# A sparsified SwiGLU feed-forward, reordered batch by batch with its output accumulated in PSUM

## Chip, core and metric

The kernel runs on one core of one Trainium2 chip. The metric is the device time of one execution in microseconds, taken as the median of the runs. The four compute engines are named as the profile names them: PE is TensorE (PEld its weight loads), DVE is VectorE, ACT is ScalarE, POOL is GpSimd; SP is the engine whose queue issues the transfers.

## What is computed

Four layers run one after the other on x of 4 batches x 512 tokens x 512 features: a graph attention, a mixture of experts, an attention over a context, and a gated feed-forward. Only the last is touched. Cut to it, the reference is

```python
def _sparsify_2to4(h):
    g = h.reshape(B, S, I // 4, 4)
    _, idx = jax.lax.top_k(jnp.abs(g), 2)
    mask = (pos == idx[..., 0:1]) | (pos == idx[..., 1:2])
    return (g * mask).reshape(B, S, I)

h = silu(xn @ w_gate) * (xn @ w_up)          # xn: layernorm of x; I = 2048
x = x + _sparsify_2to4(h) @ w_down
```

Of every four neighbouring hidden values the two of largest magnitude are kept.

## The kernel before

Every product is made of three passes (`product3`, line 70): each operand is split into a high part that the PE's fast float format holds and a low part, the rest, and hi x lo, lo x hi and hi x hi are summed in PSUM.

**Units of work.** The inner width 2048 is cut into four quarters q of 512, and a quarter into four tiles r of 128, laid out so that the four values that compete in the sparsifier lie in the four tiles at the same place. Work is done in units of one quarter and one batch. For a unit the PE makes gate and up (`pe_gate_up`, line 1411: 4 tiles x 2 x 4 x 3 = 96 matmuls with 512 columns), ACT takes silu of each tile (line 1458), DVE multiplies by up (line 1463), ACT takes magnitudes (line 2193), DVE compares and masks (`keep_two`, lines 2258 to 2289), ACT rounds to the high part (line 2199), DVE subtracts it for the low part (line 2294), and the PE multiplies with the down weights (`pe_down`, line 1427: 4 x 4 x 3 = 48 matmuls into the four banks ACC). DVE then adds the four banks to x (`evac`, line 2300).

**Order.** The outer loop is over quarters, the inner over batches (c). On the PE, gate/up of the next unit stands ahead of down of this one, so that the sparsifier's chain on ACT and DVE runs beside 96 matmuls. Gate and up have two banks each: tile r waits until DVE has multiplied tile r-2 (`hid_made`).

**Weights.** There is one copy of `w_hi[r]`, `w_lo[r]`. For a new quarter SP loads raw weights (gate/up: 512 KB for a tile, two buffers; down: 256 KB for a tile, four buffers), ACT rounds them (lines 1391, 1397) and POOL subtracts (lines 1401, 1406). ACT's queue holds the copy of gate/up tile r behind the silu of the quarter's last batch, and those of the down weights behind the first batch's sparsifying. One quarter's weights serve four units. A load of tiles 2 and 3 waits for POOL to be done with tiles 0 and 1 of the same quarter, since they share the buffers.

**Start and end.** Gate/up of unit 0 is made while the layer norms of the later batches run. ACT's queue then has the down weights of quarter 0, the last silu, and the sparsifying of unit 0 (`sparsify(0, 0, first=True)`). At the end SP stores each batch after its last addition.

The loops over quarters are hardware loops of three rounds on PE, ACT, DVE, POOL and SP; on PE, ACT and DVE the last quarter stands behind them written out.

Of the kernel before, what the change touches and what calls it, by code (L numbers as in the profile page):

```python
# [21 lines left out]
P = 128  # L22
B, N, D = 4, 512, 512
# [8 lines left out]
Q, RQ = I // (4 * P), 4  # L32
EPS = 1e-5
# [1305 lines left out]
class Units:  # L1339
# [24 lines left out]
    def at(self, u, c, r):  # L1364

        return self.R * 4 * u + (self.R * c + r)

    def bank(self, c, r):
        return (self.R * c + r) % 2
# [3 lines left out]
    def load_gate_up(self, sp, src, u, r):  # L1373
        sp.wait_ge(self.gate_up_lo, self.R * u + (r - self.slots + 1))
        sp.dma_start(self.raw_gu[:, r % self.slots, :, :],
                     src[bass.ds(self.R * u + r, 1)].rearrange("o p k n -> (o p) k n")
                     ).then_inc(self.ld_gu[r % self.slots], 16)

    def load_down(self, sp, src, u, r):
        sp.wait_ge(self.down_lo, self.R * u + (r - self.R + 1))  # L1380
        sp.dma_start(self.raw_dn[:, r, :], src[bass.ds(self.R * u + r, 1)].rearrange("o p n -> (o p) n")
                     ).then_inc(self.ld_dn[r], 16)
# [28 lines left out]
    def pe_gate_up(self, pe, u, c, tiles=None, first=False, between=None):  # L1411
        for r in tiles or range(self.R):
            if c == 0:
                pe.wait_ge(self.gate_up_lo, self.R * u + (r + 1))
            if not (first and r < 2):
                pe.wait_ge(self.hid_made, self.at(u, c, r) - 1)
            for k, bank in ((0, self.GATE), (1, self.UP)):
                for d in range(DC):
                    w = slice(P * d, P * d + P)
                    ins = product3(pe, bank[self.bank(c, r)], self.w_hi[r][:, k, w], self.w_lo[r][:, k, w],  # L1420
                                   self.x_hi[c][:, d, :], self.x_lo[c][:, d, :], d == 0, d == DC - 1)
                if k == 1:
                    ins.then_inc(self.products, 1)
                if between:
                    between()

    def pe_down(self, pe, u, c):
        pe.wait_ge(self.hid_lo_done, 4 * self.los * u + self.los * (c + 1))
        if c == 0:
            pe.wait_ge(self.down_lo, self.R * u + self.R)  # L1430
        h = c % self.hid_hi.shape[1]
        for i in range(TB):
            pe.wait_ge(self.acc_free, 16 * u + (4 * c + i + 1))
            s = slice(P * i, P * i + P)
            for r in range(self.R):
                ins = product3(pe, self.ACC[i], self.hid_hi[:, h, r, s], self.hid_lo[:, h, r, s],
                               self.w_hi[r][:, 2, :], self.w_lo[r][:, 2, :], r == 0, r == self.R - 1)
            ins.then_inc(self.acc_done, 1)

    def pe_rest(self, pe):  # L1440

        with pe.Fori(0, self.U - 1) as u:
            for c in range(4):
                self.pe_gate_up(pe, *((u, c + 1) if c < 3 else (u + 1, 0)))
                self.pe_down(pe, u, c)
        for c in range(4):
            if c < 3:
                self.pe_gate_up(pe, self.U - 1, c + 1)
            self.pe_down(pe, self.U - 1, c)

    def act_silu(self, act, u, c, r, sg, first=False):
        act.wait_ge(self.products, self.at(u, c, r) + 1)
        if not (first and r < 2):
            act.wait_ge(self.hid_made, self.at(u, c, r) - 1)
        k = self.bank(c, r)
        act.activation(sg[:, k, :], self.GATE[k], ACT.Silu).then_inc(self.silu, 1)  # L1458

    def dve_hid(self, dve, u, c, r, sg, out):  # L1460
        dve.wait_ge(self.silu, self.at(u, c, r) + 1)
        k = self.bank(c, r)
        dve.tensor_tensor(out, sg[:, k, :], self.UP[k], ALU.mult).then_inc(self.hid_made, 1)  # L1463

    def dve_wait_acc(self, dve, u, c, i):
        dve.wait_ge(self.acc_done, 16 * u + (4 * c + i + 1))
# [295 lines left out]
def image_attention(nc, outer, dram):  # L1762
# [7 lines left out]
    with ExitStack() as ctx:  # L1770
# [45 lines left out]
        with nc.Block() as block:  # L1816
# [61 lines left out]
            def _(pe):  # L1878
# [44 lines left out]
                u.pe_gate_up(pe, 0, 0, tiles=(0,), first=True)  # L1923
# [174 lines left out]
def ffn(nc, outer, dram, out):  # L2098
# [6 lines left out]
    with ExitStack() as ctx:  # L2105
# [30 lines left out]
        with nc.Block() as block:  # L2136
            @block.sync
            def _(sp):
                for r in range(2, RQ):
                    u.load_gate_up(sp, dram["ffn_gu"], 0, r)  # L2140
                with sp.Fori(1, Q) as q:
                    for r in range(2):
                        u.load_gate_up(sp, dram["ffn_gu"], q, r)
                    for r in range(RQ):
                        u.load_down(sp, dram["ffn_dn"], q, r)
                    for r in range(2, RQ):
                        u.load_gate_up(sp, dram["ffn_gu"], q, r)
                for c in range(B):
                    sp.wait_ge(u.acc_free, TB + 16 * (Q - 1) + 4 * (c + 1))
                    sp.dma_start(out[c], X[:, TB * c:TB * c + TB, :]).then_inc(stored, 16)  # L2150
                sp.wait_ge(stored, 16 * B)

            @block.gpsimd
            def _(pool):
                for r in range(1, RQ):
                    u.pool_gate_up(pool, 0, r)
                    if r + 1 < B:
                        norm.pool_rstd(pool, r + 1)
                for r in range(RQ):
                    u.pool_down(pool, 0, r)  # L2160
                with pool.Fori(1, Q) as q:
                    for r in range(RQ):
                        u.pool_gate_up(pool, q, r)
                    for r in range(RQ):
                        u.pool_down(pool, q, r)

            @block.tensor
            def _(pe):
# [8 lines left out]
                u.pe_gate_up(pe, 0, 0, tiles=range(1, RQ), first=True, between=turn_two)  # L2177
# [4 lines left out]
            def _(act):  # L2182
                u.act_gate_up(act, 0, 1, first=True)

                def sparsify(q, c, first=False):

                    s = 8 * q + 2 * c
# [6 lines left out]
                    if not first:  # L2194
                        act.wait_ge(u.acc_done, 16 * q + 4 * c)
# [5 lines left out]
                for n in PAIRS:  # L2201
# [8 lines left out]
                    if n in hidden_behind:  # L2210
                        u.act_silu(act, 0, 0, hidden_behind[n], sg, first=True)
                sparsify(0, 0, first=True)
                with act.Fori(0, Q - 1) as q:
                    for c in (1, 2, 3):
                        for r in range(RQ):
                            u.act_silu(act, q, c, r, sg)
                            if c == 3:
                                u.act_gate_up(act, q + 1, r)
                        sparsify(q, c)
                    for r in range(RQ):  # L2220
                        u.act_silu(act, q + 1, 0, r, sg)
                    sparsify(q + 1, 0)
                    for r in range(RQ):
                        u.act_down(act, q + 1, r)
                for c in (1, 2, 3):
                    for r in range(RQ):
                        u.act_silu(act, Q - 1, c, r, sg)
                    sparsify(Q - 1, c)

            @block.vector  # L2230
            def _(dve):
# [4 lines left out]
                def hidden(q, c, first=False):  # L2236
# [12 lines left out]
                    else:  # L2249
                        dve.wait_ge(u.hid_lo_done, 8 * q + 2 * c)  # L2250
# [7 lines left out]
                def keep_two(q, c, h):  # L2258

                    links = LINKS * 4 * q + LINKS * c + 4 * h  # L2260
                    half = slice(HN * h, HN * h + HN)
                    dve.wait_ge(mag_ready, 8 * q + (2 * c + h + 1))
# [28 lines left out]
                def split(q, c, h):  # L2291
                    half = slice(HN * h, HN * h + HN)
                    dve.wait_ge(u.hid_hi_done, 8 * q + (2 * c + h + 1))
# [3 lines left out]
                def evac(q, c):  # L2297
                    for i in range(TB):
                        u.dve_wait_acc(dve, q, c, i)
# [4 lines left out]
                with dve.Fori(0, Q - 1) as q:  # L2304
                    for c in range(4):
                        hidden(*((q, c + 1) if c < 3 else (q + 1, 0)))
                        evac(q, c)
                for c in range(4):
                    if c < 3:
                        hidden(Q - 1, c + 1)  # L2310
                    evac(Q - 1, c)
# [127 lines left out]
```

## Time and profile before

| | us |
|---|---|
| median of 3 runs | 1160.19 (1159.33 to 1160.71) |
| the profiled execution, its own time | 1158.17 |
| its span in the trace | 1156.5 |
| granted PE clock over the span | 0.914 of full speed |

Times of the trace are in us from the start of the span. A row of a timeline gives start, duration, engine, line, operation, what is written and read, and how often in a row; in square brackets stand the idle time in front of it and the instruction that ended that. The feed-forward's own instructions fill roughly the stretch from 597 us to the end.

### The profile page before, as it was taken

What the parts mean: (1) busy time and instruction counts of PE and PEld (TensorE: products, weight loads), DVE (VectorE), ACT (ScalarE), POOL (GpSimd) and SP (SyncE); (2) the same over time, 40 slices, a digit from 0 to 9 for tenths busy, and PEclk for the clock granted to TensorE, in tenths of its full rate; (3) what the DMA queues carried; (4) which work ended last, traced back from release to release, by engine and by line L of the source; (5) the groups of instructions that cost most, each with busy time, mean ns of one, the idle gap of its engine ahead of it and who ended that gap; (6) DMA issues with size and microseconds to landing.
All of it is one profiled execution on the core that took longest, in us unless ns stands there. A gap on an engine that the chain in (4) does not pass through costs nothing. (4 is left out here: it accounts for less than half of the span.)

```text
span 1156.5 us, 15603 instructions
## 1 busy us (share of the span) xinstructions
PE 973.7 (84%) x4579; PEld 809.0 (70%) x4580; DVE 649.1 (56%) x1383; ACT 374.7 (32%) x640; POOL 262.6 (23%) x296
## 2 busy tenths in 40 slices
PE   4997349999999974434468799999999999999996
PEld 3873249999999962322456688888888888888884
DVE  7996643322534226767887455655445455654444
ACT  5785133323343223234333212222122212222120
POOL 0464113321415104467123002110030101110000
PEclk8998669999999995666679899999999999999998
DMA  8357045531535214412012001100020100000001
GB/s 314 75 140 223 16 161 174 169 123 63 190 118 168 73 46 111 152 46 73 1 37 73 1 1 37 37 29 7 0 73 0 36 0 18 18 1 1 37 37 73
DMA packets 35421, 85.33 MB, mean 74 GB/s; under 512 B 5936, under 2 KB 6064, under 8 KB 34096
## 3 DMA queue, kind: packets, MB, share of 16 engines
q1 hardware_dynamic: 26800, 61.72, 15.4%
q0 software_dynamic: 8576, 23.08, 7.6%
q8 instruction: 20, 0.33, 0.1%
q14 instruction: 25, 0.20, 0.1%
HBM read 61.97 MB, written 22.81 MB: 73 GB/s over the span
## 5 line engine op out<-in xcount | busy, mean ns | idle before, releaser
L72 PE MATMUL ps<-f_x_lo,f_w_hi 128*128 128x512 f32 x512 | 202.9, 396 | 13.5 <-DVE f_hid L1463 6.8
L73 PE MATMUL ps<-f_x_hi,f_w_lo 128*128 128x512 f32 x512 | 201.8, 394 | 0.0
L74 PE MATMUL ps<-f_x_hi,f_w_hi 128*128 128x512 f32 x512 | 201.6, 394 | 0.0
L1463 DVE TENSOR_TENSOR f_hid<-moe_rows,ps 128x512 f32<-128x512 f32 x64 | 43.7, 684 | 198.5 <-ACT moe_rows L1458 198.3
L72 PEld LDWEIGHTS ps<-f_x_lo,f_w_hi 128*128 128x128 f32 x512 | 97.7, 191 | 35.2 <-DVE f_hid L1463 7.2
L1458 ACT ACTIVATE moe_rows<-ps 128x512 f32<-128x512 f32 x64 | 38.2, 598 | 229.3 <-PE ps L74 229.1
L74 PEld LDWEIGHTS ps<-f_x_hi,f_w_hi 128*128 128x128 f32 x512 | 97.7, 191 | 20.8
L73 PEld LDWEIGHTS ps<-f_x_hi,f_w_lo 128*128 128x128 f32 x512 | 97.8, 191 | 20.5
L72 PE MATMUL ps<-gu_w_lo,m_xT_hi 128*128 (+1 forms) x312 | 105.7, 339 | 4.0 <-DVE m_xT_lo L1705 3.8
L72 PE MATMUL ps<-f_w_lo,kv_c_hi 128*128 128x512 f32 x256 | 102.3, 400 | 5.4 <-DVE x L2300 5.4
L73 PE MATMUL ps<-f_w_hi,kv_c_lo 128*128 128x512 f32 x256 | 102.2, 399 | 0.0
L74 PE MATMUL ps<-f_w_hi,kv_c_hi 128*128 128x512 f32 x256 | 102.1, 399 | 0.0
L74 PE MATMUL ps<-gu_w_hi,m_xT_hi 128*128 (+1 forms) x312 | 101.4, 325 | 0.0
L73 PE MATMUL ps<-gu_w_hi,m_xT_lo 128*128 (+1 forms) x312 | 101.4, 325 | 0.0
L1401 POOL TENSOR_TENSOR f_w_lo<-raw,f_w_hi 128x1024 fp32r<-128x1024 f32 x16 | 38.5, 2406 | 253.4 <-ACT f_w_hi L1391 253.4
L1715 DVE TENSOR_TENSOR m_hT_lo<-ps,m_hT_hi 128x384 fp32r<-128x384 f32 x39 | 21.7, 556 | 114.0 <-ACT m_hT_hi L1656 106.9
L2199 ACT CAST kv_c_hi<-f_hid 128x1024 fp32r<-128x1024 f32 x32 | 33.6, 1050 | 149.1 <-PE ps L74 117.7
L2265 DVE TENSOR_TENSOR f_beats<-kv_c_raw 128x768 bf16<-128x768 f32 (+2 forms) x96 | 65.7, 739 | 22.0 <-ACT kv_c_raw L2193 18.8
L159 PE MATMUL ps<-ident,a_a_xn 128*128 128x128 f32 x64 | 15.7, 427 | 65.8 <-ACT a_a_xn L141 64.4
L72 PEld LDWEIGHTS ps<-gu_w_lo,m_xT_hi 128*128 128x128 f32 x312 | 59.3, 190 | 10.8 <-issue 5.3
L159 PEld LDWEIGHTS ps<-ident,a_a_xn 128*128 128x128 f32 x64 | 12.6, 223 | 69.8 <-ACT a_a_xn L141 61.1
L72 PEld LDWEIGHTS ps<-f_w_lo,kv_c_hi 128*128 128x128 f32 x256 | 48.8, 191 | 17.4 <-DVE kv_c_lo L2294 5.8
(300 smaller groups left out, 1944.8 us busy)
## 6 DMA issues: line engine op xcount, KB each, us to landing
raw<-in_moe_gu SPq DMA_DIRECT2D x32, 352.0 KB
y_scratch<-m_y SPq DMA_DIRECT2D x39, 256.0 KB
raw<-in_ffn_gu SPq DMA_DIRECT2D x16, 512.0 KB, 3.5
raw<-in_moe_dn SPq DMA_DIRECT2D x24, 256.0 KB
x<-in_x SPq DMA_DIRECT2D x4, 1024.0 KB, 11.8
gat_rows<-g_ybuf SPq DMA_DIRECT2D x16, 256.0 KB
xn_scratch<-g_xn SPq DMA_DIRECT2D x16, 256.0 KB, 3.7
raw<-in_ffn_dn SPq DMA_DIRECT2D x16, 256.0 KB, 2.6
```

What stands on the lines that cost most here:

```text
L72: eng.matmul(out, lhs_hi, rhs_lo, start=start, stop=False)
L73: eng.matmul(out, lhs_lo, rhs_hi, start=False, stop=False)
L74: return eng.matmul(out, lhs_hi, rhs_hi, start=False, stop=stop)
L159: ins = eng.transpose(bank[:, P * d:P * d + P], self.xn[:, t % self.nb, P * d:P * d + P], self.ident[:, :])
L1401: pool.tensor_tensor(self.w_lo[r][:, 0:2, :], self.raw_gu[:, r % self.slots, :, :], self.w_hi[r][:, 0:2, :].bitcast(F32), ALU.subtract).th ...
L1458: act.activation(sg[:, k, :], self.GATE[k], ACT.Silu).then_inc(self.silu, 1)
L1463: dve.tensor_tensor(out, sg[:, k, :], self.UP[k], ALU.mult).then_inc(self.hid_made, 1)
L1715: dve.tensor_tensor(hT_lo[:, k, :, :], HB.rearrange("p (r n) -> p r n", r=RE), hT_hi[:, k, :, :].bitcast(F32), ALU.subtract).then_inc(h_lo ...
L2199: act.copy(hid_hi[:, 0, :, half], hid[:, :, half]).then_inc(u.hid_hi_done, 1)
L2265: ins = dve.tensor_tensor(beats[:, at:at + n, :], mag[:, i, half].unsqueeze(1).broadcast_to([P, n, HN]), mag[:, j0:j1, half], ALU.is_ge)
```

## The change

The outer loop is now over batches (g), the inner over the four quarters. The four quarters of a batch accumulate in ACC in PSUM, and DVE adds to x once per batch, so 16 additions instead of 64. Since every unit has another quarter than the one before it, the weights are loaded, rounded and subtracted for each of the 16 units: 64 tiles of each kind instead of 16. ACT's queue has the four copies of unit 1's gate/up weights ahead of `sparsify(0, 0)`, and in each later unit the copies of the next gate/up weights behind each silu and those of its own down weights behind its sparsifying. The PE program has no loop any more, SP's is written out too, ACT's and POOL's loops have 14 rounds, and DVE has a loop of three rounds for each batch. The number of matmuls is the same.

```diff
+GROUP = 1
     def act_gate_up(self, act, u, r, first=False):
...
         if not first:
-            act.wait_ge(self.products, self.at(u - 1, 3, r) + 1)
+            act.wait_ge(self.products, self.at(u - 1, GROUP - 1, r) + 1)
...
     def act_down(self, act, u, r, first=False):
         act.wait_ge(self.ld_dn[r], 16 * u + 16)
         if not first:
-            act.wait_ge(self.acc_done, 16 * u)
+            act.wait_ge(self.acc_done, TB * GROUP * u)
...
+    def pe_down(self, pe, s, k, begin=True, end=True):
+        pe.wait_ge(self.hid_lo_done, GROUP * self.los * s + self.los * (k + 1))
+        if k == 0:
+            pe.wait_ge(self.down_lo, self.R * s + self.R)
         for i in range(TB):
-            pe.wait_ge(self.acc_free, 16 * u + (4 * c + i + 1))
+            if begin:
+                pe.wait_ge(self.acc_free, TB * GROUP * (s // Q) + (TB * k + i + 1))
...
-                               self.w_hi[r][:, 2, :], self.w_lo[r][:, 2, :], r == 0, r == self.R - 1)
+                               self.w_hi[r][:, 2, :], self.w_lo[r][:, 2, :], begin and r == 0, end and r == self.R - 1)
...
+        for g in range(B // GROUP):
+            for q in range(Q):
+                if q + 1 < Q:
+                    self.pe_gate_up(pe, Q * g + q + 1, 0, g)
+                elif g + 1 < B:
+                    self.pe_gate_up(pe, Q * (g + 1), 0, g + 1)
+                self.pe_down(pe, Q * g + q, 0, q == 0, q == Q - 1)
...
+                def load(s, q):
+                    for r in range(2):
+                        u.load_gate_up(sp, dram["ffn_gu"], s + 1, r, (q + 1) % Q)
+                    for r in range(RQ):
+                        u.load_down(sp, dram["ffn_dn"], s, r, q)
+                    for r in range(2, RQ):
+                        u.load_gate_up(sp, dram["ffn_gu"], s + 1, r, (q + 1) % Q)
+
                 for r in range(2, RQ):
-                    u.load_gate_up(sp, dram["ffn_gu"], 0, r)
...
+                    u.load_gate_up(sp, dram["ffn_gu"], 0, r, 0)
+                u.load_gate_up(sp, dram["ffn_gu"], 1, 0, 1)
+                u.load_gate_up(sp, dram["ffn_gu"], 1, 1, 1)
+                u.load_gate_up(sp, dram["ffn_gu"], 1, 2, 1)
+                u.load_gate_up(sp, dram["ffn_gu"], 1, 3, 1)
...
                 for r in range(RQ):
                     u.pool_down(pool, 0, r)
-                with pool.Fori(1, Q) as q:
+                for r in range(RQ):
+                    u.pool_gate_up(pool, 1, r)
+                with pool.Fori(1, Q * B - 1) as s:
                     for r in range(RQ):
-                        u.pool_gate_up(pool, q, r)
+                        u.pool_gate_up(pool, s + 1, r)
                     for r in range(RQ):
-                        u.pool_down(pool, q, r)
+                        u.pool_down(pool, s, r)
...
+                for r in range(RQ):
+                    u.act_gate_up(act, 1, r)
                 sparsify(0, 0, first=True)
...
+                def unit(s, k, last):
+                    for r in range(RQ):
+                        u.act_silu(act, s, k, r, sg)
+                        if k == GROUP - 1 and not last:
+                            u.act_gate_up(act, s + 1, r)
+                    sparsify(s, k)
+                    if k == 0:
                         for r in range(RQ):
...
+                            u.act_down(act, s, r)
+
+                with act.Fori(1, Q * B - 1) as s:
+                    unit(s, 0, False)
+                unit(Q * B - 1, 0, True)
...
                 hidden(0, 0, first=True)
...
+                for g in range(B):
+                    with dve.Fori(0, Q - 1) as q:
+                        hidden(Q * g + q + 1, 0)
+                    if g + 1 < B:
+                        hidden(Q * (g + 1), 0)
+                    evac(g)
```

## Rows read from the trace of the kernel before

**Rows 1.** The page, busy time, share of the span and instructions.

```profile
PE 973.7 (84%) x4579; PEld 809.0 (70%) x4580; DVE 649.1 (56%) x1383; ACT 374.7 (32%) x640; POOL 262.6 (23%) x296
```

**Rows 2.** Windows: us, busy time (instructions) by engine, granted clock, DMA share, GB/s.

```profile
638.50:645.30 6.80, 0.05 (x1) 0.00 (x0) 6.33 (x16) 2.03 (x3) 0.00 (x0) 0.69 0.00 0
645.30:651.20 5.90, 5.90 (x14) 4.64 (x15) 0.55 (x1) 0.00 (x0) 0.00 (x0) 0.50 0.00 0
659.30:692.30 33.00, 33.00 (x146) 27.06 (x145) 17.65 (x40) 6.51 (x8) 0.00 (x0) 1.00 0.00 0
675.20:677.70 2.50, 2.50 (x13) 2.07 (x12) 2.50 (x6) 0.60 (x1) 0.00 (x0) 1.00 0.00 0
1121.20:1132.20 11.00, 11.00 (x48) 8.65 (x46) 8.73 (x24) 2.57 (x3) 0.00 (x0) 1.00 0.00 0
1137.70:1142.90 5.20, 5.20 (x12) 4.08 (x13) 1.63 (x3) 0.00 (x0) 0.00 (x0) 0.50 0.49 202
```

**Rows 3.** Timeline of ACT, the end of unit 0's silu and its magnitudes.

```profile
627.71 0.60 ACT L1458 ACTIVATE moe_rows<-ps 128x512 f32<-128x512 f32 x1
629.06 2.01 ACT L2193 ACTIVATE kv_c_raw<-f_hid 128x1024 f32<-128x1024 f32 x2 [0.75 <-DVE f_hid L1463]
```

**Rows 4.** Timeline of POOL, weight subtractions.

```profile
626.18 5.05 POOL L1406 TENSOR_TENSOR f_w_lo<-raw,f_w_hi 128x512 fp32r<-128x512 f32 x4 [5.90 <-ACT f_w_hi L1397]
710.61 2.40 POOL L1401 TENSOR_TENSOR f_w_lo<-raw,f_w_hi 128x1024 fp32r<-128x1024 f32 x1 [79.38 <-ACT f_w_hi L1391]
726.94 2.41 POOL L1401 TENSOR_TENSOR f_w_lo<-raw,f_w_hi 128x1024 fp32r<-128x1024 f32 x1 [3.04 <-ACT f_w_hi L1391]
773.48 5.68 POOL L1406 TENSOR_TENSOR f_w_lo<-raw,f_w_hi 128x512 fp32r<-128x512 f32 x4 [44.14 <-ACT f_w_hi L1397]
```

**Rows 5.** SP's queue, and the raw buffers' transfers, issue to landing.

```profile
620.47 0.34 SPq L1375 DMA_DIRECT2D raw<-in_ffn_gu  x1
...
713.18 0.33 SPq L1375 DMA_DIRECT2D raw<-in_ffn_gu  x1
...
DMA to landing us min/median/max: 2.6/3.5/3.6
```

**Rows 6.** Timeline of DVE: first comparisons (L2265), a split, an addition to x.

```profile
630.15 2.84 DVE L2265 TENSOR_TENSOR f_beats<-kv_c_raw 128x768 bf16<-128x768 f32 x3 [1.13 <-ACT kv_c_raw L2193]
694.78 1.90 DVE L2265 TENSOR_TENSOR f_beats<-kv_c_raw 128x768 bf16<-128x768 f32 x3 [1.13 <-ACT kv_c_raw L2193]
727.84 3.26 DVE L2265 TENSOR_TENSOR f_beats<-kv_c_raw 128x768 bf16<-128x768 f32 x3 [1.20 <-ACT kv_c_raw L2193]
771.89 2.36 DVE L2294 TENSOR_TENSOR kv_c_lo<-f_hid,kv_c_hi 128x1024 fp32r<-128x1024 f32 x2
774.17 2.48 DVE L2300 TENSOR_TENSOR x<-ps,x 128x512 f32<-128x512 f32 x4
```

**Rows 7.** Timeline of ACT in the steady stretch.

```profile
709.00 0.60 ACT L1458 ACTIVATE moe_rows<-ps 128x512 f32<-128x512 f32 x1 [2.17 <-PE ps L74]
709.50 1.04 ACT L1391 CAST f_w_hi<-raw 128x1024 fp32r<-128x1024 f32 x1
714.44 0.60 ACT L1458 ACTIVATE moe_rows<-ps 128x512 f32<-128x512 f32 x1 [3.91 <-PE ps L74]
...
742.07 0.60 ACT L1458 ACTIVATE moe_rows<-ps 128x512 f32<-128x512 f32 x1 [0.82 <-PE ps L74]
...
771.83 1.05 ACT L2199 CAST kv_c_hi<-f_hid 128x1024 fp32r<-128x1024 f32 x1 [1.20 <-DVEq L2289]
772.79 2.18 ACT L1397 CAST f_w_hi<-raw 128x512 fp32r<-128x512 f32 x4
775.06 0.60 ACT L1458 ACTIVATE moe_rows<-ps 128x512 f32<-128x512 f32 x1
```

**Rows 8.** Timelines of ACT and PE at the last unit.

```profile
1134.52 1.04 ACT L2199 CAST kv_c_hi<-f_hid 128x1024 fp32r<-128x1024 f32 x1 [1.11 <-DVEq L2289]
```
```profile
1137.68 0.77 PE L72 MATMUL ps<-f_w_lo,kv_c_hi 128*128 128x512 f32 x1 [5.36 <-DVE x L2300]
```

More of the change, by code:

```diff
@@ L1362, in __init__, with at, bank, in_group @@
         self.acc_done, self.acc_free = sem(tag + "acc_done"), sem(tag + "acc_free")
[L1364 to L1373, printed above, removed]
+    def at(self, s, k, r):
+        return self.R * GROUP * s + (self.R * k + r)
+    def bank(self, r):
+        return r % 2
+    def in_group(self, eng, g, body):
+        with eng.Fori(0, Q - 1) as q:
+            body(Q * g + q, q, False)
+        body(Q * g + Q - 1, Q - 1, True)
+    def load_gate_up(self, sp, src, u, r, q):
         sp.wait_ge(self.gate_up_lo, self.R * u + (r - self.slots + 1))
         sp.dma_start(self.raw_gu[:, r % self.slots, :, :],
-                     src[bass.ds(self.R * u + r, 1)].rearrange("o p k n -> (o p) k n")
+                     src[bass.ds(self.R * q + r, 1)].rearrange("o p k n -> (o p) k n")
                      ).then_inc(self.ld_gu[r % self.slots], 16)
-    def load_down(self, sp, src, u, r):
+    def load_down(self, sp, src, u, r, q):
         sp.wait_ge(self.down_lo, self.R * u + (r - self.R + 1))
-        sp.dma_start(self.raw_dn[:, r, :], src[bass.ds(self.R * u + r, 1)].rearrange("o p n -> (o p) n")
+        sp.dma_start(self.raw_dn[:, r, :], src[bass.ds(self.R * q + r, 1)].rearrange("o p n -> (o p) n")
                      ).then_inc(self.ld_dn[r], 16)
@@ L1407, in pool_down, with pe_gate_up @@
                            ALU.subtract).then_inc(self.down_lo, 1)
-    def pe_gate_up(self, pe, u, c, tiles=None, first=False, between=None):
+    def pe_gate_up(self, pe, s, k, c, tiles=None, first=False, between=None):
         for r in tiles or range(self.R):
-            if c == 0:
-                pe.wait_ge(self.gate_up_lo, self.R * u + (r + 1))
+            if k == 0:
+                pe.wait_ge(self.gate_up_lo, self.R * s + (r + 1))
             if not (first and r < 2):
-                pe.wait_ge(self.hid_made, self.at(u, c, r) - 1)
-            for k, bank in ((0, self.GATE), (1, self.UP)):
+                pe.wait_ge(self.hid_made, self.at(s, k, r) - 1)
+            for j, bank in ((0, self.GATE), (1, self.UP)):
                 for d in range(DC):
                     w = slice(P * d, P * d + P)
-                    ins = product3(pe, bank[self.bank(c, r)], self.w_hi[r][:, k, w], self.w_lo[r][:, k, w],
+                    ins = product3(pe, bank[self.bank(r)], self.w_hi[r][:, j, w], self.w_lo[r][:, j, w],
                                    self.x_hi[c][:, d, :], self.x_lo[c][:, d, :], d == 0, d == DC - 1)
-                if k == 1:
+                if j == 1:
                     ins.then_inc(self.products, 1)
@@ L1456, in act_silu @@
             act.wait_ge(self.hid_made, self.at(u, c, r) - 1)
-        k = self.bank(c, r)
+        k = self.bank(r)
         act.activation(sg[:, k, :], self.GATE[k], ACT.Silu).then_inc(self.silu, 1)
@@ L1461, in dve_hid @@
         dve.wait_ge(self.silu, self.at(u, c, r) + 1)
-        k = self.bank(c, r)
+        k = self.bank(r)
         dve.tensor_tensor(out, sg[:, k, :], self.UP[k], ALU.mult).then_inc(self.hid_made, 1)
     def dve_wait_acc(self, dve, u, c, i):
-        dve.wait_ge(self.acc_done, 16 * u + (4 * c + i + 1))
+        dve.wait_ge(self.acc_done, TB * GROUP * u + (TB * c + i + 1))
 def moe(nc, outer, dram):
@@ L1922, in _ @@
                 pe.wait_ge(fnorm.lo_done, TB)
-                u.pe_gate_up(pe, 0, 0, tiles=(0,), first=True)
+                u.pe_gate_up(pe, 0, 0, 0, tiles=(0,), first=True)
             @block.scalar
@@ L2138, in _ @@
             def _(sp):
-                for r in range(2, RQ):
-                    u.load_gate_up(sp, dram["ffn_gu"], 0, r)
[L2141 to L2147, printed above, removed]
+                def load(s, q):
[5 more added lines that the diff above has]
+                        u.load_gate_up(sp, dram["ffn_gu"], s + 1, r, (q + 1) % Q)
+                for r in range(2, RQ):
+                    u.load_gate_up(sp, dram["ffn_gu"], 0, r, 0)
[4 more added lines that the diff above has]
+                for g in range(B):
+                    for q in range(Q):
+                        s = Q * g + q
+                        if 1 <= s < Q * B - 1:
+                            load(s, q)
+                for r in range(RQ):
+                    u.load_down(sp, dram["ffn_dn"], Q * B - 1, r, Q - 1)
                 for c in range(B):
-                    sp.wait_ge(u.acc_free, TB + 16 * (Q - 1) + 4 * (c + 1))
+                    sp.wait_ge(u.acc_free, TB + TB * (c + 1))
                     sp.dma_start(out[c], X[:, TB * c:TB * c + TB, :]).then_inc(stored, 16)
@@ L2176, in _ @@
                 turn_two()
-                u.pe_gate_up(pe, 0, 0, tiles=range(1, RQ), first=True, between=turn_two)
+                u.pe_gate_up(pe, 0, 0, 0, tiles=range(1, RQ), first=True, between=turn_two)
                 pe.wait_ge(norm.lo_done, T)
@@ L2185, in sparsify @@
                 def sparsify(q, c, first=False):
-                    s = 8 * q + 2 * c
+                    s = 2 * GROUP * q + 2 * c
                     act.wait_ge(u.hid_made, u.at(q, c, RQ))
@@ L2194, in sparsify @@
                     if not first:
-                        act.wait_ge(u.acc_done, 16 * q + 4 * c)
+                        act.wait_ge(u.acc_done, TB * GROUP * q + TB * c)
                     for h in range(2):
@@ L2211, in _ @@
                         u.act_silu(act, 0, 0, hidden_behind[n], sg, first=True)
+                for r in range(RQ):
+                    u.act_gate_up(act, 1, r)
                 sparsify(0, 0, first=True)
-                with act.Fori(0, Q - 1) as q:
-                    for c in (1, 2, 3):
-                        for r in range(RQ):
[L2216 to L2228, printed above, removed]
+                def unit(s, k, last):
+                    for r in range(RQ):
+                        u.act_silu(act, s, k, r, sg)
+                        if k == GROUP - 1 and not last:
+                            u.act_gate_up(act, s + 1, r)
+                    sparsify(s, k)
+                    if k == 0:
+                        for r in range(RQ):
+                            u.act_down(act, s, r)
+                with act.Fori(1, Q * B - 1) as s:
+                    unit(s, 0, False)
+                unit(Q * B - 1, 0, True)
             @block.vector
@@ L2249, in hidden @@
                     else:
-                        dve.wait_ge(u.hid_lo_done, 8 * q + 2 * c)
+                        dve.wait_ge(u.hid_lo_done, 2 * GROUP * q + 2 * c)
                         for r in range(RQ):
@@ L2303, in _ @@
                 hidden(0, 0, first=True)
[L2304 to L2311, printed above, removed]
+                for g in range(B):
+                    with dve.Fori(0, Q - 1) as q:
[3 more added lines that the diff above has]
+                    evac(g)
 def build(nc, dram, out):
```

28 lines of the change are left out of this document (8 added, 20 removed).

## The prediction

> **What bounds the kernel now.** I read the page's shares first. The PE is busy for 84% of the span, DVE for 56%, ACT for 32%, POOL for 23% [rows 1]. Shares mix four layers, so the windows of the feed-forward come next [rows 2]: in a steady unit (659.3 to 692.3) the PE is busy for all of 33.0 us at the full granted clock, DVE for 17.65, ACT for 6.51, POOL for none. The timeline of ACT gives the beat [rows 7]: a unit's first silu comes at 742.07 and the next unit's at 775.06, so a unit takes 32.99 us, and tiles follow each other by 714.44 - 709.00 = 5.44 us, which is 24 matmuls at 227 ns. Gate and up take 4 x 5.44 = 21.8 us and down the other 11.2 (48 at 233 ns). No engine but the PE sets the pace between 645 and 1132 us.
>
> The PE is idle at the two ends. From 638.5 to 645.3 it has no work [rows 2]: it has done tiles 0 and 1 of unit 1 and waits for a bank, while unit 0's sparsifying holds DVE and ACT. From 1132.2 to 1137.7 it waits for the last unit's sparsifying [rows 8]. After both stalls it runs at half clock: 14 matmuls in 5.9 us and 12 in 5.2 [rows 2], that is 0.42 to 0.43 us each in place of 0.23, which costs 14 x 0.195 = 2.7 and 12 x 0.20 = 2.4 us.
>
> So the change is worth what it does to the PE's queue: to its pace, to the slack in the middle, and to the chains at the two ends.
>
> **Additions to x, 48 fewer.** Four take 2.48 us [rows 6], so DVE loses 12 x 2.48 = 30 us of work. The PE is full in the same windows in which they run, so they cost nothing now and give nothing. Only the last counts: the PE's final down waits for one (0.6 us) behind the last split, and this wait goes, but a later one takes its place (below).
>
> **Matmuls.** Their number is the same. Written-out code has a row: in 1121.2 to 1132.2, past the loop, 48 matmuls take 11.0 us, the loop's pace [rows 2]. I take 0 for the unrolling and for the open accumulation. ACT's loop edge, now passed 14 times, lies between the copies that end at 772.79 + 2.18 = 774.97 and the silu at 775.06 [rows 7]: 0.1 us off the path, so 0.
>
> The Trainium skill's "Runtime: NRT & Kernel Launch", section Instruction fetch mechanics, says that a taken branch outside the fetched pages forces a fetch before execution goes on. By that rule the two branches that the PE's queue loses would give a little back; the rows above show no stall at an edge, and I give it no term.
>
> **Weights in the middle, 12 more rounds.** ACT gets 4 x 1.04 + 2.18 = 6.3 us a unit, POOL 4 x 2.40 + 5.68 = 15.3 [rows 4, 7], SP 3 MB in 33 us. They fit; the question is what stands behind them.
> - Gate/up. The copy of tile r waits for the same products as the silu in front of it, so it delays nothing, unless its load is late. Tiles 2 and 3 are loaded behind POOL's tiles 0 and 1 of the same unit, 3.5 us each [rows 5]. With POOL's down subtractions first (see below), POOL ends tile 0 some 13.5 us after the PE began the unit, and the load lands at 17.2; silu 2 is due at 16.3, so the copy behind it is at most 0.5 us late, harmless. All four are subtracted by 26 us, and the PE wants the first at 32.7.
> - Down. The four copies stand between the high-part copies and the next unit's first silu. Once per quarter that is so already: 772.79 to 774.97, and the silu starts at 775.06, when it is due [rows 7]. But in that unit POOL's last gate/up subtraction did not block the comparisons. Where it does (726.94), three comparisons take 3.26 us and not 1.90 [rows 4, 6]. With both, the first silu is 1.4 us late, its multiplication ends at about 777.6, or 778.6 where four additions stand ahead on DVE. The PE begins the unit at 775.06 - 5.44 = 769.6 and wants that bank two tiles later, at 780.5. Slack 1.8 to 2.8 us in every unit: cost 0. POOL ends the down subtractions near 780.7, the PE wants them at 769.6 + 21.8 = 791.4: 0.
>
> The Trainium skill's page "SBUF — State Buffer", section Terms, says of the shared port pair of DVE and GpSimd that the loser "fully blocks". The trace agrees for the comparisons (3.26 against 1.90). Whether it also holds for the work that now lies beside POOL is the third rival.
>
> **The start.** Here the change puts a chain on the path. Before, ACT goes from the last silu (627.71) to the magnitudes at 629.06 [rows 3]. Now the four copies of unit 1 stand between. The copies of tiles 0 and 1 start at 628.2 and 629.2; their loads are in (the second was issued at 620.47 [rows 5]). POOL is busy with the down weights until 626.18 + 5.05 = 631.2 [rows 4]. It ends tile 0 at 633.6 and tile 1 at 636.0. SP issues 0.17 us later (710.61 + 2.40 to 713.18) and a load lands in 3.5 [rows 4, 5]: tile 2 at 637.3, tile 3 at 639.7. ACT copies tile 3 until 640.8, and only then takes the magnitudes: 640.8 - 629.06 = **11.7 us later**. DVE's first comparisons start beside POOL's last subtraction, 3.26 in place of 2.84 [rows 6]: 0.4 more. Everything behind, up to the multiplication that frees the PE's bank, moves by **12.1 us**. The PE itself gets its weights for unit 1 from 633.7 on and has tiles 0 and 1 done before 648 even at half clock, so that wait is inside the other. It goes on at about 657.4, not 645.3.
>
> Bounds: both loads at 2.6 us, the fastest landing, 11.2; the second load behind the first, 1.2 more, 13.3.
>
> **The end.** Before, the last down waits for the splits and one addition and starts at 1137.68 [rows 8]. Now the down weights of unit 15 wait for their turn too: the copy of tile 0 starts 0.96 us after the last high-part copy (771.83 to 772.79 [rows 7]), at 1135.5, POOL starts 0.69 later (773.48) and needs 5.05 to 5.68 for four [rows 4]: 1141.2 to 1141.9. With 0.1 for the hand-over the PE starts at 1141.6: **+3.9 us** (3.6 to 4.3). The four additions and the last store behind it are as before.
>
> **The clock.** At both ends the stall gets longer. Bounds: no half-clock stretch at all, -5.1 us (2.7 + 2.4), and both twice as long, +5.1. I take the nearest rows, the stretches as they are now: 0.
>
> **Sum.** 12.1 + 3.9 = 16.0 us. On the profiled execution's 1158.17 that is 1174.2. The median of the runs is 2.0 us above that execution, so I give 1160.2 + 16.0 = **1176.2**.
>
> **Rivals.**
> 1. *Additions slow the PE (faster than before).* If DVE's reads of PSUM take the banks from the PE, 48 gone give up to 48 x 0.68 = 32.8 us, and 1176.2 - 32.8 = 1143. It decides from 0.4 us per addition on (18.3 us over 48). Against it: additions fill 675.2 to 677.7, and 13 matmuls touch these 2.5 us, where 227 ns each gives 11 or 12 whole ones and one cut at an edge [rows 2, 7]. Chance 0.02.
> 2. *The start is covered.* If ACT's copies of tiles 2 and 3 found their loads in place, only 4 us of copies would come ahead of the magnitudes, which start 3.4 us later; with the blocked comparisons and the end that is +7.7, 1168. Against it: two raw buffers, and SP's wait for POOL. If both ends were covered, no change, 1160. Chances 0.03 and 0.03.
> 3. *POOL holds DVE in every unit.* The down subtractions now follow a blocked comparison and lie beside DVE's split, additions and first multiplication. If these wait for all of them (5.05 us), slack of 1.8 to 2.8 is passed by 2.3 to 3.2 us in some 14 units: +38, 1214. The skill's SBUF page speaks for it where DVE reads two SBUF tensors. Against it: at 771.89 the splits take 2.36 and the additions 2.48 beside POOL's four, which are the ones stretched (5.68 against 5.05) [rows 4, 6]. Chance 0.05.
>
> **The numbers.** My forecast has 0.87. Its own range: at least 11.2 + 3.6 = 14.8, with 3 of the clock's 5.1 off 1172; at most 13.3 + 4.3 = 17.6 and 4 us for slips in the middle or a longer half-clock stretch, 1182. The three rivals lie outside it and hold 0.13 together, which may be left out, so I widen it by 1 us only for how the runs spread: 1171 to 1183. About 0.2%, 2.3 us, can be told from no change. Slower: 0.87 + 0.05 + 0.03 = 0.95; same 0.03; faster 0.02.
>
> **What would show it.** In the profile after: magnitudes of unit 0 near 640.8, behind a copy whose release is a transfer; a PE stall that ends at 657; a period of 32.99 us with no PE idle time down to the last unit; the last down released by POOL's subtraction, 10 us after the one before it ended; comparisons of 3.26 us in every unit. Wrong would be: a period over 33.0 (rival 3), a matmul pace other than 227 and 233 ns (rival 1), or magnitudes before 635 (rival 2).

## The result: 1.29% slower, and the profile after

The changed kernel takes 1175.18 us (median of 4 runs, 1174.19 to 1176.62) against 1160.45 for the kernel before, 14.7 us more; the ratio is 1.0129, 95% interval 1.0116 to 1.0141. The profiled execution has a span of 1174.1 us, an own time of 1175.8 and a mean granted clock of 0.908.

The page shows more work beside the PE and the same work on it: DVE 12 us less (30 us of additions are gone, but comparisons beside POOL take longer), ACT 68 us and POOL 182 us more, and twelve more rounds of weights from HBM.

```profile
PE 979.1 (83%) x4579; PEld 811.9 (69%) x4580; DVE 636.7 (54%) x1335; ACT 443.0 (38%) x736; POOL 444.9 (38%) x392
...
HBM read 99.72 MB, written 22.81 MB: 104 GB/s over the span
```

None of it reaches the PE in the middle. Windows of a steady unit and of the two stretches behind a stall (us, then busy time and instructions of PE, PEld, DVE, ACT, POOL, then granted clock, DMA share, GB/s):

```profile
659.50:664.40 4.90, 4.90 (x12) 3.83 (x13) 0.43 (x1) 0.50 (x1) 3.85 (x2) 0.50 0.34 109
692.30:725.30 33.00, 33.00 (x146) 27.06 (x145) 16.73 (x37) 12.15 (x17) 15.24 (x9) 1.00 0.32 96
1155.80:1160.60 4.80, 4.78 (x13) 3.79 (x14) 0.00 (x0) 0.00 (x0) 0.00 (x0) 0.58 0.00 0
```

ACT is busy for 12.15 us where it was for 6.51 and POOL for 15.24 where it was idle, and the PE is as full as in [rows 2]: 146 matmuls touch either steady window.

The start, on ACT's timeline: the four copies of unit 1 (L1398) stand between the last silu and the magnitudes (L2213), and the last two are released by transfers.

```profile
630.14 0.60 ACT L1462 ACTIVATE moe_rows<-ps 128x512 f32<-128x512 f32 x1
630.64 1.98 ACT L1398 CAST f_w_hi<-raw 128x1024 fp32r<-128x1024 f32 x2
639.29 1.05 ACT L1398 CAST f_w_hi<-raw 128x1024 fp32r<-128x1024 f32 x1 [6.67 <-DMA raw<-in_ffn_gu]
641.80 1.05 ACT L1398 CAST f_w_hi<-raw 128x1024 fp32r<-128x1024 f32 x1 [1.46 <-DMA raw<-in_ffn_gu]
642.75 2.00 ACT L2213 ACTIVATE kv_c_raw<-f_hid 128x1024 f32<-128x1024 f32 x2
```

From silu to magnitudes it was 1.35 us [rows 3]; it is 12.61. DVE's first comparisons then meet POOL's last subtraction, as in the slow row of [rows 6]. In later units it is the same: the first comparisons take 3.24 to 3.25 us in units 0 to 14, and 1.90 in unit 15, which has no gate/up weights behind it. POOL's row, and DVE's:

```profile
640.41 4.92 POOL L1408 TENSOR_TENSOR f_w_lo<-raw,f_w_hi 128x1024 fp32r<-128x1024 f32 x2 [2.18 <-ACT f_w_hi L1398]
643.84 3.24 DVE L2285 TENSOR_TENSOR f_beats<-kv_c_raw 128x768 bf16<-128x768 f32 x3 [12.38 <-ACT kv_c_raw L2213]
```

The PE waits for the bank until 659.48 and for POOL's down weights until 1155.82, and is without a stall in between. (Ahead of the first wait it also stood still from 630.1 to 636.0, until POOL had subtracted tile 0 of unit 1, and then ran 12 matmuls at half clock. It was done with tiles 0 and 1 at 649.5, ten us before the bank was free, so none of this shows in the time.) The rows at the end have POOL's four subtractions last before the PE:

```profile
659.48 0.76 PE L73 MATMUL ps<-f_x_lo,f_w_hi 128*128 128x512 f32 x1 [9.96 <-DVE f_hid L1467]
...
1149.43 2.17 ACT L1404 CAST f_w_hi<-raw 128x512 fp32r<-128x512 f32 x4
1150.12 5.56 POOL L1413 TENSOR_TENSOR f_w_lo<-raw,f_w_hi 128x512 fp32r<-128x512 f32 x4 [25.88 <-ACT f_w_hi L1404]
1155.82 0.77 PE L73 MATMUL ps<-f_w_lo,kv_c_hi 128*128 128x512 f32 x1 [9.62 <-POOL f_w_lo L1413]
```

The layers ahead of the feed-forward vary by some us from execution to execution (the last silu of unit 0 lies between 627.7 and 634.4 in the profiles of this study), so I count from that silu. Four stretches make the rest of the span; each number is the difference of two start times in the timelines (the stall counts from the start of unit 14's last matmul, so it is 0.39 us longer than the idle time in the brackets):

| us | silu to PE's next tile | to last matmul of unit 14 | stall | to the end | sum |
|---|---|---|---|---|---|
| before | 17.59 | 486.63 | 5.75 | 18.8 | 528.8 |
| after | 29.34 | 486.33 | 10.01 | 18.3 | 544.0 |
| difference | +11.75 | -0.30 | +4.26 | -0.5 | +15.2 |

### The profile page after: what moved, and what is told of

The parts are those of the page before. It is cut to its first block and busy times, and to the rows that moved or that the text cites. A ratio compares the mean times of both kernels' runs of the same rounds, so it can differ in the third digit from the quotient of the medians.

```text
span 1174.1 us, 16043 instructions
## 1 busy us (share of the span) xinstructions
PE 979.1 (83%) x4579; PEld 811.9 (69%) x4580; DVE 636.7 (54%) x1335; ACT 443.0 (38%) x736; POOL 444.9 (38%) x392
## 5 line engine op out<-in xcount | busy, mean ns | idle before, releaser
L73 PE MATMUL ps<-f_x_lo,f_w_hi 128*128 128x512 f32 x512 | 204.2, 399 | 23.9 <-DVE f_hid L1467 10.0
L1408 POOL TENSOR_TENSOR f_w_lo<-raw,f_w_hi 128x1024 fp32r<-128x1024 f32 x64 | 153.2, 2406 | 113.6 <-ACT f_w_hi L1398 113.5
L1413 POOL TENSOR_TENSOR f_w_lo<-raw,f_w_hi 128x512 fp32r<-128x512 f32 x64 | 90.1, 1441 | 207.0 <-ACT f_w_hi L1404 207.0
L2285 DVE TENSOR_TENSOR f_beats<-kv_c_raw 128x768 bf16<-128x768 f32 (+2 forms) x96 | 80.9, 896 | 34.3 <-ACT kv_c_raw L2213 30.4
L1398 ACT CAST f_w_hi<-raw 128x1024 fp32r<-128x1024 f32 x64 | 66.7, 1043 | 10.5 <-DMA raw<-in_ffn_gu 9.1
L160 PE MATMUL ps<-ident,a_a_xn 128*128 128x128 f32 x64 | 15.7, 427 | 65.6 <-ACT a_a_xn L142 64.2
L1575 POOL TENSOR_TENSOR dn_w_lo<-raw,dn_w_hi 128x1536 f32 (+1 forms) x7 | 24.5, 3507 | 112.1 <-DVE dn_w_hi L1733 112.1
```

The costliest lines, as they stand in the source:

```text
L73: eng.matmul(out, lhs_hi, rhs_lo, start=start, stop=False)
L1408: pool.tensor_tensor(self.w_lo[r][:, 0:2, :], self.raw_gu[:, r % self.slots, :, :], self.w_hi[r][:, 0:2, :].bitcast(F32), ALU.subtract).th ...
L1413: pool.tensor_tensor(self.w_lo[r][:, 2, :], self.raw_dn[:, r, :], self.w_hi[r][:, 2, :].bitcast(F32), ALU.subtract).then_inc(self.down_lo, 1)
L1575: pool.tensor_tensor(rt["dn_w_lo"][:, at], rt["raw_dn"], rt["dn_w_hi"][:, at].bitcast(F32), ALU.subtract).then_inc(dn_lo, 1)
L2285: ins = dve.tensor_tensor(beats[:, at:at + n, :], mag[:, i, half].unsqueeze(1).broadcast_to([P, n, HN]), mag[:, j0:j1, half], ALU.is_ge)
```

## The experiments

The theory: the two ends are all that the change costs. Rivals: the further weights cost something in every unit, through ACT's queue or through POOL holding DVE; or the dropped additions give something that hides a larger cost.

**1. Magnitudes first.** On the changed kernel, ACT's copies move behind unit 0's magnitudes:

```diff
+                    if first:
+                        for r in range(3):
+                            u.act_gate_up(act, 1, r)
                     if not first:
                         act.wait_ge(u.acc_done, TB * GROUP * q + TB * c)
...
-                for r in range(RQ):
-                    u.act_gate_up(act, 1, r)
                 sparsify(0, 0, first=True)
```

with tile 3 behind the high parts.

> The changed kernel with one difference: ACT takes unit 0's magnitudes first, then copies gate/up tiles 0 to 2 of unit 1, then the high parts of unit 0, then tile 3. Theory (the start costs 11.7 us because the magnitudes stand behind copies that wait for transfers): the PE gets unit 1's weights about 7 us after the last silu, so it idles there, but the bank is free by the time that tiles 0 and 1 are done; against the kernel before some 1 to 2 us are left of the start, and the end costs 4 as it does in the changed kernel: about 1165, 10 us under the changed kernel. Rival (the cost comes from the twelve further rounds of weights, spread over the units, or from POOL holding DVE): the order at the start changes little, and it stays at 1173 to 1175.

Measured: 1170.43 us, ratio to the kernel before 1.0078 (1.0066 to 1.0091), where the changed kernel has 1.0129. The start matters, but it gives 5 to 6 us and not the 10 expected. From silu to the next tile it takes 655.91 - 631.99 = 23.9 us. The magnitudes come at 1.35 us again, yet three of DVE's steps are stretched. Its timeline:

```profile
634.43 4.92 DVE L2288 TENSOR_TENSOR f_beats<-kv_c_raw 128x768 bf16<-128x768 f32 x3 [1.12 <-ACT kv_c_raw L2213]
639.50 2.24 DVE L2296 TENSOR_TENSOR moe_rows<-f_beats 128x256 bf16<-128x256 bf16 x1
...
643.31 3.64 DVE L2308 SCALAR_TENSOR_TENSOR f_hid<-moe_rows,f_hid 128x256 f32<-128x256 bf16 x4
```

and POOL's beside it:

```profile
636.36 5.23 POOL L1408 TENSOR_TENSOR f_w_lo<-raw,f_w_hi 128x1024 fp32r<-128x1024 f32 x2 [0.90 <-ACT f_w_hi L1398]
643.85 2.48 POOL L1408 TENSOR_TENSOR f_w_lo<-raw,f_w_hi 128x1024 fp32r<-128x1024 f32 x1 [2.26 <-ACT f_w_hi L1398]
```

In the kernel before the comparisons took 2.84 [rows 6], such a sum 0.29 and the four masks 1.43:

```profile
633.75 0.29 DVE L2276 TENSOR_TENSOR moe_rows<-f_beats 128x256 bf16<-128x256 bf16 x1
635.00 1.43 DVE L2285 SCALAR_TENSOR_TENSOR f_hid<-moe_rows,f_hid 128x256 f32<-128x256 bf16 x4
```

That is 2.1, 1.95 and 2.2 us more, 6.2 together, which is the 6.3 that is left of the start. The theory of my expectation had left POOL out.

**2. Last down weights early.** On the changed kernel, unit 15's down weights go to the place of its gate weights, tile by tile behind its silus:

```diff
+    def act_down_last(self, act, u, r):
+        act.wait_ge(self.ld_dn[r], 16 * u + 16)
+        act.wait_ge(self.products, self.at(u, 0, r) + 1)
+        act.copy(self.w_hi[r][:, 0, :], self.raw_dn[:, r, :]).then_inc(self.down_hi, 1)
```

> The changed kernel with one difference: the down weights of unit 15 are rounded and subtracted into the place of its own gate weights, tile by tile as soon as gate/up of unit 15 is done with them, so they are ready before the last sparsifying ends. Theory (the end costs 4.3 us because the last down waits for POOL's four subtractions): the last down starts when the splits are done, 9.4 us minus 4.3 minus 0.7 for the addition that is no longer waited for: 5 us under the changed kernel, about 1170. Rival (the wait moves to the splits only in name, as POOL's work now falls on DVE's comparisons): the splits come later by up to the 5 us of POOL's work, and nothing is gained, 1175.

Measured: 1172.60 us, ratio 1.0091 (1.0078 to 1.0104), so 0.4% or 4.4 us under the changed kernel, as the theory has it (5). The stall is 5.15 us in place of 10.01, and the last down is released by the split (DVE's timeline):

```profile
1152.77 2.36 DVE L2321 TENSOR_TENSOR kv_c_lo<-f_hid,kv_c_hi 128x1024 fp32r<-128x1024 f32 x2
```

POOL's four subtractions lie ahead of the comparisons, which take 1.90 us, so they cost DVE nothing, and the rival is out.

**3. Both.** The two edits above in one kernel.

> Both differences of the two kernels above together. Theory: the two ends are all that the change costs, so with both mended the batch-by-batch order with 64 weight tiles of each kind takes the time of the kernel before, 1160 with 1 or 2 us either way. Rival (something is lost in the middle, too): 1163 or more.

Measured: 1166.97 us, ratio 1.0051 (1.0038 to 1.0064): 5 to 6 us over the kernel before. By the number the rival (1163 or more) was right, by the place it was not. The four stretches are 23.94, 485.39, 5.15 and 18.7 us: the middle is 1.2 us shorter than before (7 slow matmuls behind the start's stall and not 14), the stall at the end 0.6 us shorter, and what is left is the start, +6.35, as in the first experiment.

**4. Quarter by quarter with the weights of every unit.** The changed kernel's queues with the old order, 64 additions and no open accumulation:

```diff
-                self.pe_down(pe, Q * g + q, 0, q == 0, q == Q - 1)
+        for s in range(Q * B):
+            if s + 1 < Q * B:
+                self.pe_gate_up(pe, s + 1, 0, (s + 1) % B)
+            self.pe_down(pe, s, 0)
...
+                with dve.Fori(0, Q - 1) as q:
+                    for c in range(B):
+                        hidden(B * q + (c + 1), 0)
+                        evac(B * q + c, c)
```

> The changed kernel's weights and queues with the order of before: quarter by quarter, every down product into PSUM afresh and added to x after each unit (64 additions), but the same quarter's weights loaded, rounded and subtracted again for each of the 16 units. Theory (the whole cost is that of the weights at the two ends; accumulation in PSUM and 48 fewer additions give nothing): 1175 to 1176, as the changed kernel. Rival (the accumulation and the dropped additions give something that hides a larger cost of the weights): slower than the changed kernel by what they give, up to 1208.

Measured: 1176.15 us, ratio 1.0121 (1.0106 to 1.0136), the changed kernel's 1.0129 inside. DVE is busy for 19.03 us of 33, with the additions, and the PE as before:

```profile
692.00:725.00 33.00, 33.00 (x146) 27.06 (x145) 19.03 (x41) 12.25 (x17) 15.24 (x9) 1.00 0.32 96
```

So the order and the accumulation are worth nothing that these runs can tell (some 2 us); the weights are the cost.

**5. No additions in three quarters.** On the kernel before, so that what these quarters add to x is left out:

```diff
+                        if not add:
+                            dve.sem_inc(u.acc_free, 1)
+                            continue
```

> The kernel before, with the additions of the first three quarters to x left out (48 of 64; the semaphore is still raised), so their contribution is missing from x. Theory (the PE is full while DVE adds, so an addition costs nothing): 1160.2, no change. Rival (additions slow the PE, 0.4 us or more each): 1142 or less.

Measured: 1161.98 us against 1161.08, ratio 1.0008 (0.9999 to 1.0017). No change. 48 additions cost the PE nothing.

**6 and 7. ACT's down copies twice and three times.** On the changed kernel, to measure the slack of the middle:

```diff
             act.wait_ge(self.acc_done, TB * GROUP * u)
+            for j in range(1):
+                act.copy(self.w_hi[r][:, 2, :], self.raw_dn[:, r, :]).then_inc(self.extra, 1)
+                act.wait_ge(self.extra, 4 * u + (1 * r + j - 3))
```

(For three times: range(2), 8 * u and 2 * r + j - 7.)

> The changed kernel, but ACT copies each of the down tiles of units 1 to 15 twice, 2.2 us more a unit plus 0.1 for each hand-over. Theory (between the first silu of a unit and the PE's need of its bank there are 2.8 us of slack): 2.2 to 2.6 us fit, the middle keeps its 32.99 us, and only the end gets longer, by 2.2 to 2.6: about 1178. Rival (the middle has no slack): 14 x 2.4 more, about 1209.

Measured: 1179.72 us, ratio 1.0156 (1.0141 to 1.0172). One set makes the silu 2.6 us later. The middle takes 489.30 us, 3 more than 486.33 over 14 units: 0.2 us a unit. The slack is some 2.4 us, under the 2.8 that I had worked out. The units behind four additions lose no more than the others, as the later silu leaves DVE the time to end these first. The end did not get longer (10.03 against 10.01): POOL started 0.65 us later but took 4.93 us for its four and not 5.56, since it no longer met DVE's split.

> The changed kernel, but ACT copies each of the down tiles of units 1 to 15 three times, 4.4 to 5.2 us more a unit. Theory (2.8 us of slack): 1.6 to 2.4 us a unit are not covered; 14 units and the end give 14 x 2.0 + 4.8 = 33, about 1208, and more if the PE's clock falls in the stalls. Rival (slack is larger than 5 us): 1180.

Measured: 1240.54 us, ratio 1.0687 (1.0671 to 1.0703), far over the expected 1208. Two sets make the silu 5.2 us later. The timeline of the PE shows 14 stalls like these:

```profile
736.23 0.47 PE L73 MATMUL ps<-f_x_lo,f_w_hi 128*128 128x512 f32 x1 [2.51 <-DVE f_hid L1471]
...
773.71 0.47 PE L73 MATMUL ps<-f_x_lo,f_w_hi 128*128 128x512 f32 x1 [2.59 <-DVE f_hid L1471]
```

A period is about 37.4 us and not 33.0: 2.7 are stall, and 1.7 is clock. Behind 13 of the 14 stalls the granted clock falls for 7 or 8 matmuls, 0.43 us apart in place of 0.23; behind the one that ends at 773.71 it does not, and that period is 35.7 us. Windows of a period with a slow stretch, in two parts, and of the start of the period without one (the granted clock is the third column from the right):

```profile
736.00:741.00 5.00, 4.78 (x14) 3.85 (x15) 0.77 (x2) 1.73 (x3) 4.83 (x3) 0.67 0.44 145
741.00:773.50 32.50, 30.12 (x131) 24.24 (x129) 15.96 (x35) 15.35 (x22) 9.91 (x7) 1.00 0.23 74
773.50:778.50 5.00, 4.79 (x21) 4.00 (x22) 0.75 (x2) 1.64 (x3) 4.83 (x3) 1.00 0.50 151
```

**8. Both chains covered, on the kernel before.** Since all that could be gained lies at the two ends, the old order with weights once per quarter, and the PE's two waits taken out:

```diff
+                    if last:
+                        keep_two(q, c, 0)
+                        evac(q, c - 1, (0, 1))
+                        split(q, c, 0, last=True)
+                        keep_two(q, c, 1)
+                        evac(q, c - 1, (2, 3))
+                        split(q, c, 1)
+                        return
                     for h in range(2):
-                        keep_two(q, c, h)
+                        keep_two(q, c, h, second)
+                        if first:
+                            dve.wait_ge(u.down_lo, 2)
+                            u.dve_hid(dve, 0, 1, h, sg, ahead[:, h, :])
```

with ACT's silus of unit 1 in the same places, `ahead` two of the idle raw down buffers (SP's next down loads wait until unit 1 is split), and the last down in two halves, each behind its own split; the first half's operands lie in the place of the last gate weights.

> The kernel before (quarter by quarter, weights once per quarter), with the two sparsifying chains covered that the PE waits for. At the start, silu and multiplication of unit 1's tiles 0 and 1 go in between the steps of unit 0's sparsifying, into the idle raw down buffers, so the PE has its banks back in time. At the end, the last unit is masked, split and multiplied by halves of 256 tokens, its first half in the place of the last gate weights. Theory (what is left to gain lies at the two ends): the 6.8 us of stall and 2.7 of half clock at the start go, and the last down starts at about the end of the one before, with its second half 2 us later: 9.5 + 6 = 15 us under the kernel before, about 1145. Rival (the chains of units 1 and 15 themselves get longer, and the stall only moves by a unit): 1157 to 1160.

Measured: 1147.23 us, ratio 0.9881 (0.9866 to 0.9896): 13.9 us faster than the kernel before. The start has no stall. At the end the first half of the last down follows without a gap, and the second waits 1.9 us. Behind that stall the matmuls start 0.23 us apart from the second on, and the window shows the full clock:

```profile
1132.69 0.39 PE L74 MATMUL ps<-f_w_hi 128*128 128x512 f32 x1
1134.99 0.50 PE L72 MATMUL ps<-f_w_lo,kv_c_hi 128*128 128x512 f32 x1 [1.91 <-DVE kv_c_lo L2345]
1135.32 0.39 PE L73 MATMUL ps<-f_w_hi,kv_c_lo 128*128 128x512 f32 x1
1135.55 0.40 PE L74 MATMUL ps<-f_w_hi,kv_c_hi 128*128 128x512 f32 x1
```

```profile
1134.90:1140.00 5.10, 5.01 (x22) 4.07 (x23) 1.92 (x4) 0.00 (x0) 0.00 (x0) 1.00 0.44 180
```

**9. POOL beside the masks.** On the kernel before, to measure the contention that experiments 1 and 3 showed, away from everything else:

```diff
+                pool.wait_ge(u.down_lo, RQ)
+                pool.wait_ge(u.hid_made, RQ)
...
+                for k in range(2):
+                    pool.tensor_tensor(idle[:, k], u.raw_gu[:, 0], u.raw_gu[:, 1],
+                                       ALU.subtract).then_inc(pool_extra, 1)
```

> The kernel before, but POOL makes two needless subtractions of 128x1024 into the idle raw down buffers right after unit 0's down weights, beside unit 0's comparisons and masks; nothing waits for them but loads that have 100 us to spare. In the kernel with the magnitudes first, three such subtractions lay there, and from unit 0's magnitudes to its last high-part copy it took 19.2 us and not 13.0. Theory (POOL's subtractions hold DVE's two-input work, and that is what was left of the start's cost): two cost 4 us, 1.5 to 2.4 each, on the chain that the PE waits for, about 1165. Rival (the 19.2 us came from ACT's wait for a transfer): no change, 1161.

Measured: 1165.67 us against 1159.58, ratio 1.0055 (1.0040 to 1.0070). POOL's two lie inside DVE's three comparisons:

```profile
633.16 5.79 POOL L2169 TENSOR_TENSOR raw<-raw 128x1024 f32<-128x1024 f32 x2
```

```profile
631.96 7.26 DVE L2275 TENSOR_TENSOR f_beats<-kv_c_raw 128x768 bf16<-128x768 f32 x3 [1.13 <-ACT kv_c_raw L2203]
```

7.26 against 2.84 is 4.4 us, and the PE's next tile comes 651.53 - 629.52 = 22.0 us after the silu against 17.6: 4.4 us. The theory stands for these 4.4 us: ACT copies no weights and waits for no transfer in this stretch. The medians show 6.1; the single runs scatter from 1163.1 to 1168.8, and the profiled one took 1163.8.

**10. Start covered alone.** Experiment 8 without its end:

```diff
-                self.pe_down(pe, self.U - 1, c)
-        self.pe_down_last(pe, self.U - 1, 3)
+            self.pe_down(pe, self.U - 1, c)
...
-                    sparsify(Q - 1, c, last=c == 3)
+                    sparsify(Q - 1, c)
```

> The kernel before with the start covered alone: unit 1's first two tiles go through ACT and DVE in between the steps of unit 0's sparsifying; the end is as in the kernel before. Theory: 6.8 us of stall and 2.7 us of half clock go, the rest of the gain of the kernel with both chains covered (13.9) belongs to the end: about 1151.5. Rival (the end gives the larger part): 1155 or more.

Measured: 1152.91 us against 1159.58, ratio 0.9934 (0.9921 to 0.9946): 6.7 us by the medians, 7.7 by the ratio. In the profile the stretch from silu to the last matmul of unit 14 is 1127.07 - 632.49 = 494.6 us against 504.2, 9.6 less, as expected; the runs show 2 to 3 us less of it. From the silu to the end of the span the kernel of experiment 8 takes 513.1 us and this one 519.2, so the end gives the other 6.1. Where the 2 to 3 us went isn't settled. Experiment 8 lacks some 2 us in the same way (13.9 by the medians, 528.8 - 513.1 = 15.7 in the profile), so something ahead of the silu may have become longer in both kernels: the layers ahead of the last silu took 632.5 us here and 627.7 in the profile of before, but 632.7 in experiment 8, and 630.7 in experiment 5, which differs from before only behind that point.

## Why the prediction was right

Forecast 1176.2 in 1171 to 1183, measured 1175.2; forecast +16.0, measured +14.7, and +15.2 in the profiles from the last silu on.

**The middle costs nothing: held.** 486.33 us against 486.63, and the steady window is full. The 0.3 us are the two slow matmuls fewer behind the first stall (12 and 14). Experiments 4 and 5 show that neither the open accumulation nor the dropped additions give anything, which leaves rival 1 nothing. I had a slack of 2.8 us in most units and 1.8 where additions stand ahead. In the trace the first multiplication of a unit ends 2.3 to 2.7 us ahead of tile 2's first matmul, and 1.7 in units 5, 9 and 13; some 0.15 of that is the hand-over from DVE to the PE. With experiment 6's 2.6 us more nothing is left. The comparisons of 3.26 us in every unit came too, but for the last (1.90).

**The start, +12.1: measured +11.75.** Magnitudes 11.3 us later (I had 11.7) and 0.5 for the rest of the chain (I had 0.4, with comparisons of 3.26 us; they took 3.24). The links were as worked out: POOL's down weights, tile 0, load, copy. My lower bound was no bound, though: the landing of 2.6 us in [rows 5] is that of the 256 KB down loads, and the gate/up loads took 3.4 to 3.6. Moving the magnitudes ahead (experiment 1) took away only half of this. That the other half came back through POOL speaks against the price of my second rival: with its loads in place, POOL's subtractions would have fallen on DVE's masks as they did in experiment 1, and 1168 was probably some us too low.

**The end, +3.9: measured +4.26**, 9.62 us of stall released by POOL's subtraction. Experiment 2 takes 4.9 us off that stall: the 4.3, and the 0.6 of the addition that the kernel before waited for.

**The clock, 0: -0.8 together.** The stretches behind the two stalls were no longer than before, although both stalls were: 12 slow matmuls at the start and not 14, and 9 at the end and not 12. Taking the nearest rows was right to within 1 us, but the -0.8 is luck: behind the same 9.6 us of idle time at the end the changed kernel has 9 slow matmuls, experiment 1 has 6 and experiment 6 has 10, at 0.2 us each.

**Rival 3, POOL holds DVE in every unit: not in the middle, but real.** I gave it 0.05 for the work that lies beside POOL in a steady unit, and there the trace shows no stall. It isn't a test of the whole rival, for DVE's work comes first there: POOL starts 1.6 us after the splits do, these take 2.36 us as before, and POOL's four are the ones that are stretched (5.67 us against 4.97 at the start). What I did not see is that its place is the start, once the magnitudes are no longer late. The page "SBUF — State Buffer" of the Trainium skill, section Terms, has DVE and GpSimd lock a shared port pair, with the loser fully blocked. Experiment 9 agrees: two subtractions, which take 4.8 us alone, add 4.4 us to three comparisons.

The median of the runs was 1.3 us under the forecast's +16.0: 0.35 from the start, 0.8 from the clock, -0.35 from the end. The other 0.5 lies ahead of the last silu or in the scatter of the runs.

## What to carry to other kernels

Where the bounding engine is full in the middle, work that is added or taken away on the others has a price only at the edges: list what each queue holds there, in order, and look for a wait on a transfer ahead of the chain that everybody waits for. Two copies, whose weights the PE came to use 19 us later and more, made the magnitudes 11.3 us late, because they waited for transfers and stood in front of them. Taking away a wait is not the same as taking away its cost, for the work that was kept apart by it may now collide. And slack should be measured, by doubling a filler, before a schedule that needs it is called free: here 2.6 us more nearly fitted and 5.2 did not, and a stall of the second, with the slow matmuls behind it, cost 1.6 times its own length.

## What was not expected of the hardware

In experiment 7 the PE is idle for 2.4 to 2.9 us in each of 14 units, and behind 13 of these stalls the granted clock falls for 7 or 8 matmuls: some 1.7 us a unit on top of the stall. Behind the 14th (2.59 us) it does not, nor behind the single stall of 1.9 us in experiment 8. And the half-clock stretch did not grow with the stall in front of it: 14 slow matmuls behind 6.8 us before, 12 behind 10.0 after, 7 behind 4.0 in experiment 3. What sets its length these runs don't show.
